# Selection rounds over three of each segment's sorted eight, and the check of the tie flags on GpSimd

### What does this kernel compute?

```python
scores = jnp.einsum('bthd,bghd->bhtg', Q, K) / np.sqrt(DH)      # 4 heads, G = 1601
topv, topi = jax.lax.top_k(scores, K_TOP)                         # K_TOP = 32
probs = jax.nn.softmax(topv, axis=-1)
attn = jnp.zeros_like(scores).at[bi, hi, ti, topi].set(probs)
attn_mean = attn.mean(axis=1)
c_t = jnp.einsum('btg,bgd->btd', attn_mean, V)
```

### What was edited?

The four selection rounds read the three largest of each segment's eight (28x3 candidates) in place of all eight. The other five of each segment (28x5) are scanned once for their eight largest; these are put beside the eight largest that the rounds left over, and one more scan of those 16 gives the last eight of the 32. The mark for ties also covers the case that the 32nd value is not below the 24th. The flags of a step were moved by a DMA into one partition and reduced by five VectorE instructions; now GpSimd compares them and reduces them over partitions twice, to one value for the step and one for each head, and VectorE only reads the values.

```diff
--- before.py
+++ after.py
@@ -37,6 +37,7 @@
 SCALE = float(np.float32(1.0) / np.sqrt(np.float32(DH)))
 PENALTY = 1.0e38
 COUNTED = G - 2 * (TOPK - 1) - 1
+NEAR = 3
 LOWEST = -3.4e38
 
 
@@ -178,7 +179,8 @@
         avg = sb("avg", [P, G])
         wkb = avg[:, 0:NH * DV]
         cand = sb("cand", [P, 2, NSEG, 8])
-        cand2 = sb("cand2", [P, NSEG * 8])
+        cand2 = sb("cand2", [P, NSEG, NEAR])
+        last = sb("last", [P, 16])
         top = sb("top", [P, 2, NH, TOPK])
         etop = sb("etop", [P, NH, TOPK])
         ngmax = sb("ngmax", [P, NH])
@@ -188,9 +190,6 @@
         counts = sb("counts", [P, NH])
         tie = sb("tie", [P, NH])
         flag = sb("flag", [P, NH])
-        flagrow = sb("flagrow", [1, P * NH])
-        headf = sb("headf", [1, NH])
-        anyf = sb("anyf", [1, 1])
         anyi = sb("anyi", [1, 1], I32)
         headi = sb("headi", [1, NH], I32)
         cT = sb("cT", [P, T])
@@ -260,9 +259,9 @@
 
         pen_ready = sem("pen_ready"); wqk_ps = sem("wqk_ps"); wqk_ready = sem("wqk_ready"); v_ps = sem("v_ps")
         v_ready = sem("v_ready"); x1T_ps = sem("x1T_ps"); x1T_ready = sem("x1T_ready"); q_ps = sem("q_ps")
-        q_ready = sem("q_ready"); s_ps = sem("s_ps"); s_ready = sem("s_ready"); flags_ready = sem("flags_ready")
+        q_ready = sem("q_ready"); s_ps = sem("s_ps"); s_ready = sem("s_ready"); flags_ready = sem("flags_ready"); heads_ready = sem("heads_ready")
         top_found = sem("top_found"); counted = sem("counted"); ties_ready = sem("ties_ready")
-        flags_moved = sem("flags_moved"); top_ready = sem("top_ready"); etop_ready = sem("etop_ready")
+        top_ready = sem("top_ready"); etop_ready = sem("etop_ready")
         ssum_ready = sem("ssum_ready"); lnsum_ready = sem("lnsum_ready"); ebias_ready = sem("ebias_ready")
         prob_ready = sem("prob_ready"); masked_ready = sem("masked_ready"); aT_ps = sem("aT_ps")
         aT_ready = sem("aT_ready"); c_ps = sem("c_ps"); c_ready = sem("c_ready")
@@ -340,10 +339,6 @@
             sp.dma_start(moe_b2[:, :], a["moe_b2"]).then_inc(ld_moe, 16)
             for g in range(END):
                 t, k = divmod(g, NH)
-                if k == 0 and 1 <= t <= B * R:
-
-                    sp.wait_ge(flags_ready, t)
-                    sp.dma_start(flagrow[:, :].rearrange("o (p k) -> o p k", k=NH), flag[:, :]).then_inc(flags_moved, 16)
                 b = g // (NH * R)
                 if values_at(g) and b + 1 < B:
 
@@ -477,8 +472,12 @@
                     pool.wait_ge(ties_ready, t)
                     pool.wait_ge(counted, NH * t)
                     if t >= 2:
-                        pool.wait_ge(flags_moved, 16 * (t - 1))
+                        pool.wait_ge(heads_ready, 2 * (t - 1))
                     pool.tensor_tensor(flag[:, :], counts[:, :], tie[:, :], ALU.add).then_inc(flags_ready, 1)
+                    pool.wait_ge(flags_ready, t)
+                    link(pool.tensor_scalar(flag[:, :], flag[:, :], COUNTED - 0.5, None, ALU.is_lt))
+                    pool.tensor_reduce(anyi[:, :], flag[:, :], mybir.AxisListType.XYZWC, ALU.max).then_inc(heads_ready, 1)
+                    pool.tensor_reduce(headi[:, :], flag[:, :], mybir.AxisListType.C, ALU.max).then_inc(heads_ready, 1)
                 if 1 <= t <= B * R and k == 1:
 
                     pool.wait_ge(lnsum_ready, t)
@@ -1294,9 +1293,6 @@
                 link(nc.vector.tensor_copy(tmask[:, :, :].rearrange("p b r -> p (b r)"), tmask8[:, :]))
                 dve.sem_inc(params_ready, 1)
 
-            def flat(c_):
-                return c_.rearrange("p n e -> p (n e)")
-
             segments = [0] * (TILES + AHEAD)
 
             def segment_max(g, n):
@@ -1316,20 +1312,24 @@
 
                 t, k = divmod(g, NH)
                 tk = top[:, t % 2, k, :]
-                holes = [7]
+                holes = [8]
 
                 def next_chunk():
                     segment_max(g + 1, -(-(NSEG - segments[g + 1]) // holes[0]))
                     holes[0] -= 1
 
-                src = flat(cand[:, g % 2])
-                link(nc.vector.max(tk[:, 0:8], src), True, next_chunk)
-                for j in range(1, 4):
-                    link(nc.vector.match_replace(cand2[:, :], tk[:, 8 * j - 8:8 * j], src, LOWEST), True, next_chunk)
-                    if j == 1 and k == 1 and t >= 1:
-                        summed(t - 1)
-                    src = cand2[:, :]
-                    link(nc.vector.max(tk[:, 8 * j:8 * j + 8], src), True, next_chunk)
+                near, far = cand[:, g % 2, :, 0:NEAR], cand[:, g % 2, :, NEAR:8]
+                link(nc.vector.max(tk[:, 0:8], near), True, next_chunk)
+                link(nc.vector.match_replace(cand2[:, :, :], tk[:, 0:8], near, LOWEST), True, next_chunk)
+                if k == 1 and t >= 1:
+                    summed(t - 1)
+                link(nc.vector.max(tk[:, 8:16], cand2[:, :, :]), True, next_chunk)
+                link(nc.vector.match_replace(cand2[:, :, :], tk[:, 8:16], cand2[:, :, :], LOWEST), True, next_chunk)
+                link(nc.vector.max(tk[:, 16:24], cand2[:, :, :]), True, next_chunk)
+                link(nc.vector.match_replace(cand2[:, :, :], tk[:, 16:24], cand2[:, :, :], LOWEST), True, next_chunk)
+                link(nc.vector.max(last[:, 8:16], far), False)
+                link(nc.vector.max(last[:, 0:8], cand2[:, :, :]), True, next_chunk)
+                link(nc.vector.max(tk[:, 24:32], last[:, :]), True, next_chunk)
                 assert segments[g + 1] == NSEG or g + 1 == TILES
                 dve.sem_inc(top_found, 1)
 
@@ -1342,8 +1342,9 @@
 
                 if t:
                     dve.wait_ge(flags_ready, t)
-                link(TTN(tie[:, :], top[:, t % 2, :, TOPK - 2], top[:, t % 2, :, TOPK - 1], ALU.subtract))
-                TS(tie[:, :], tie[:, :], 0.0, -4.0 * G, ALU.is_equal, ALU.mult).then_inc(ties_ready, 1)
+                link(TTN(tie[:, :], top[:, t % 2, :, TOPK - 2], top[:, t % 2, :, TOPK - 9], ALU.min))
+                link(TTN(tie[:, :], tie[:, :], top[:, t % 2, :, TOPK - 1], ALU.subtract))
+                TS(tie[:, :], tie[:, :], 0.0, -4.0 * G, ALU.is_le, ALU.mult).then_inc(ties_ready, 1)
 
             def exact(t, k):
 
@@ -1362,13 +1363,8 @@
                 dve.drain()
 
             def checked(t):
-                dve.wait_ge(flags_moved, 16 * (t + 1))
-                link(nc.vector.tensor_reduce(headf[:, :], flagrow[:, :].rearrange("o (p k) -> o k p", k=NH), AX, ALU.min))
-                link(TS(headf[:, :], headf[:, :], COUNTED - 0.5, None, ALU.is_lt))
-                link(nc.vector.tensor_copy(headi[:, :], headf[:, :]), False)
-                link(nc.vector.tensor_reduce(anyf[:, :], headf[:, :], AX, ALU.add))
-                link(nc.vector.tensor_copy(anyi[:, :], anyf[:, :]))
-                found = dve.value_load(anyi[0:1, 0:1], min_val=0, max_val=NH)
+                dve.wait_ge(heads_ready, 2 * (t + 1))
+                found = dve.value_load(anyi[0:1, 0:1], min_val=0, max_val=1)
                 with dve.If(found > 0):
                     for k in range(NH):
                         in_head = dve.value_load(headi[0:1, k:k + 1], min_val=0, max_val=1)
```

### What did one profiled run look like?

The page is one execution under the profiler, slowest core; times in us unless marked ns, Lnnn a source line. Parts: engine busy times, 40 slices in busy tenths (PEclk is TensorE's granted clock), DMA queues, the critical chain, the costliest instruction groups (busy, mean ns, idle before and its releaser), DMA issues.

```text
span 764.3 us, 8538 instructions
## 1 busy us (share of the span) xinstructions
PE 510.2 (67%) x2610; PEld 383.1 (50%) x2610; DVE 603.5 (79%) x1965; ACT 403.7 (53%) x662; POOL 146.1 (19%) x143
## 2 busy tenths in 40 slices
PE   2246458446766874584776879857978827695596
PEld 1134336335555542252553667734756726575386
DVE  3989999989988698798969898789897787654322
ACT  1729534236133253667457597477688473940152
POOL 0432013323010000231303313124013024100100
PEclk9758658779789996667697989998989968899689
DMA  7100000000007000000100000100000000000000
GB/s 251 51 0 1 0 0 1 0 0 1 0 4 258 0 1 1 0 1 1 32 2 0 1 0 1 41 0 1 2 0 1 8 0 1 1 1 8 0 1 7
DMA packets 6749, 13.07 MB, mean 17 GB/s; under 512 B 2237, under 2 KB 5418, under 8 KB 6314
## 3 DMA queue, kind: packets, MB, share of 16 engines
q1 hardware_dynamic: 6698, 12.48, 5.1%
HBM read 11.81 MB, written 0.52 MB: 16 GB/s over the span
## 4 chain that ended last, share of the span: by engine, by line
DVE 48%; PE 25%; ACT 12%; issue 9%; POOL 3%; DMA 1%; SPq 1%; DVEq 1%; POOLq 0%; ACTq 0%
DVE cand L1313 6%; PE M L1024 6%; DVE big L1389 6%; PE TT L1013 6%; DVE big L1125 5%; DVE big L1131 4%; DVE big L1118 4%; PE M L936 3%; DVE shared L1105 3%; DVE cand L1328 2%; ACT att L647 2%; PE S L862 2%; ACT big L617 2%; DVE top L1332 2%; POOL rstd L378 2%
## 5 line engine op out<-in xcount | busy, mean ns | idle before, releaser
L862 PE MATMUL S<-ctxT,QT 97*128 97x512 f32 (+1 forms) x256 | 113.4, 592 | 43.6 <-ACT big L617 32.5
L1313 DVE MAX8 cand<-big 128x8 f32<-128x57 f32 (+1 forms) x896 | 126.4, 202 | 1.2 <-ACT big L617 1.2
L862 PEld LDWEIGHTS S<-ctxT,QT 97*128 97x128 f32 x256 | 53.3, 218 | 105.3 <-issue 62.2
L785 PE MATMUL S<-early,sel 96*128 96x256 bf16 x128 | 25.7, 340 | 90.0 <-DVEq L1133 61.5
L547 ACT ACTIVATE big<-big,a_neg 128x255 f32<-128x255 f32 x128 | 52.1, 494 | 49.6 <-DVEq L1107 49.6
L795 PE MATMUL M<-big,ident 128*128 128x256 f32 x256 | 75.9, 463 | 3.1 <-DVE big L1131 3.1
L1013 PE MATMUL TT<-x2T,moe_w 128*128 128x256 f32 x256 | 70.4, 424 | 10.6 <-ACT shared L683 10.2
L1125 DVE TENSOR_TENSOR_SCAN big<-big 128x1024 f32<-128x1024 f32 x32 | 71.7, 2283 | 3.4 <-ACT big L547 1.2
L683 ACT ACTIVATE shared<-TT,cols 128x256 f32<-128x256 f32 x128 | 52.2, 472 | 35.3 <-PE TT L1013 34.9
L1024 PE MATMUL M<-moe_w,shared 128*128 128x128 f32 x512 | 64.1, 283 | 9.2 <-DVEq L1490 8.5
L1389 DVE SCALAR_TENSOR_TENSOR big<-big,top,att 128x1601 f32<-128x1601 f32 x32 | 58.9, 1883 | 13.1 <-ACT att L647 11.8
(11 more groups left out here) (254 smaller groups left out, 942.7 us busy)
## 6 DMA issues: line engine op xcount, KB each, us to landing
moe_w<-in_moe_w SPq DMA_DIRECT2D x2, 2048.0 KB
ctxT<-in_ctxT SPq DMA_DIRECT2D x4, 600.4 KB
wts<-in_wts SPq DMA_DIRECT2D x1, 1444.0 KB, 8.1
dft<-in_dft SPq DMA_DIRECT2D x1, 768.0 KB, 10.4
rows<-in_rows SPq DMA_DIRECT2D x1, 644.5 KB, 10.4
xs_<-in_x SPq DMA_DIRECT2D x1, 512.0 KB, 4.4
V<-in_conv SPq DMA_DIRECT2D x1, 512.0 KB, 8.9
idft<-in_idft SPq DMA_DIRECT2D x1, 512.0 KB, 11.7
```

What stands on the lines that cost most here:

```text
L862: mm(S[:, 512 * q:512 * q + w], QT[:, k, r * P:(r + 1) * P], ctxT[:, b % 2, 512 * q:512 * q + w], start=True, stop=True).then_inc(s_ps, 1)
L1313: link(nc.vector.max(cand[:, g % 2, q, :], s[:, t % 2, k, q * SEG:end]), q == NSEG - 1)
```

### How fast was the old version?

| | before |
|---|---|
| time, median of 3 runs | 765.28 us (764.5 to 765.97) |
| the profiled execution: time, span | 766.29 us, 764.3 us |
| granted TensorE clock, mean | 0.837 |
| VectorE busy | 603.5 us (79%), 1965 instructions |
| TensorE matmul busy | 510.2 us (67%) |
| ScalarE busy | 403.7 us (53%) |
| GpSimd busy | 146.1 us (19%), 143 instructions |
| chain that ended last, shares | VectorE 48%, TensorE 25%, ScalarE 12%, issue 9%, GpSimd 3% |

### Faster or slower?

New time over old: 0.9913, so faster.

| | before | after |
|---|---|---|
| time, median | 765.62 us (4 runs, 764.5 to 766.37) | 758.59 us (4 runs, 757.22 to 760.32) |
| ratio | | 0.9913, 95% interval 0.9891 to 0.9936 |
| profiled execution: time, span | 766.29 us, 764.3 us | 760.32 us, 758.5 us |
| granted TensorE clock, mean | 0.837 | 0.829 |
| VectorE busy | 603.5 us | 572.3 us |

The kernel is 7.0 us faster, by 0.9%. VectorE's busy time fell by 31.2 us, so of the work that was taken from it less than a quarter reached the end.

What follows compares the result with a forecast made beforehand. VectorE was taken to set the pace in the attention steps. Rounds (24 us) and check (12 us) spare it about 36 us; 60% kept, 22 us, gives 743 us, range 731 to 758.

Steps and rivals of the forecast that it cites:

- the share that reaches the end: Of about 36 us spared VectorE, 60% or 22 us was to shorten the kernel, the rest turning into waiting.
- The cost of the rounds: Selection rounds on VectorE: seven scans shrink, two are added; net 0.75 us less per tile, 24 us over 32 tiles.
- The cost of the check: Flag check moved to GpSimd: VectorE spared 1.5 us per step after one more tie instruction, 12 us over 8 steps.
- Slow partition reductions: GpSimd reductions take some 5 us each, VectorE waits, layer norms are held up: about 772 us; slower given 0.07.
- another chain: At each change of sequence, 32 us from a GpSimd sum over ScalarE and TensorE to VectorE; VectorE's savings there become waiting.

### Why was the prediction wrong: the share that reaches the end?

The prediction was 743 us (731 to 758), and the kernel took 758.59 us. The direction was right, and the gain, 22 us forecast and 7.0 us measured, was missed threefold.

**The cost of the rounds: right.** Seven scans shrink from 224 to 84 elements; 1.05 ns per element was assumed, and the scans went from 377 to 231 ns. The estimate was 0.75 us of VectorE per tile, net of two added scans. A tile whose four rounds, with the scans between them, took 5.6 us in the chain before (404.23 to 409.85 us) has a counterpart of 4.9 us after (607.75 to 612.62 us).

**The cost of the check: right.** 1.7 us per step were to go, and compare and reductions on GpSimd were to fit into 3.6 us behind the flags. From the last scan to the start of the softmax it was 3.1 us and is 1.4 us, and compare and reductions were done 1.1 us after the flags' end (331.05 to 332.13 us).

**Slow partition reductions, the strongest way to the other side (772 us): did not occur.** The prediction feared some 5 us for each; they took 0.33 and 0.42 us.

**The share that reaches the end: wrong, and this is the step that failed.** The prediction held that VectorE sets the pace, since it is busy nearly without a gap and carries 48% of the chain that ended last. It took a third of each sequence as bound by another chain, and kept 60% of the 36 us that VectorE was to be spared. Only the third was read from the chain; that the rest would pass nearly whole was assumed from how busy VectorE is. It was 7.0 of 36 us, 19% (22% of the 31.2 us by which VectorE's busy time fell). The main cause: a step is set by a circuit through all engines, and most of what VectorE was spared stands beside it. The circuit goes from the masking of the last two heads on VectorE over the sums on GpSimd, or the last head's round and its count on ScalarE, to the transposes and the product with V on TensorE, to ScalarE's copy of the context, and only then, in ScalarE's order, to the exponentials of the next step's top 32. The first round and the check of each step run while TensorE works on that product or ScalarE on what stands behind the copy, so they can end earlier without anything starting earlier. The numbers:

- One more VectorE scan of 1.83 us in each of 8 steps made the changed kernel 2.8 us slower when it stood ahead of the reading of the flags, and 14.3 us slower ahead of the masking of the third head. In the traces the product with V ahead of the last of these exponentials then started 2.5 and 12.4 us later.
- With the check alone changed, the kernel took 767.18 us, a ratio of 1.0005 (0.9985 to 1.0024), for 12 us less of VectorE's busy time. With the rounds alone changed it took 760.04 us, a ratio of 0.9926 (0.9902 to 0.9951), so nearly all of the gain is the rounds'.
- The start of the softmax on VectorE ran ahead of the kernel before by 5.0 us in the first step and by 14.0 us in the last. The exponentials behind it on ScalarE were also 5.0 us ahead in the first step, where no context precedes them, and only 9.0 us in the last: seven steps, each to be spared 4.5 us by the prediction's count, gave 4.0 us together.
- Already in the kernel before, the exponentials of the top 32 followed the copy of the context at the distances that they keep after the change (5.75, 7.9 or 10.8 us, within 0.2 us) in six of seven steps. What lies between is other work in ScalarE's order. In three of these steps VectorE had started the softmax 5.5 to 8.9 us earlier. There the reading of the flags was off the path before anything was taken from it.

**What became of the rest.** Part of it is waiting of VectorE: for exponentials 11.8 us before and 18.8 after, for the exponentials of the top 32 2.0 and 8.2, for the experts' products 10.2 and 19.7. Part meets a second way of nearly the same length: once the fourth head's round ended earlier, a copy of ScalarE waited for GpSimd's two sums of 3.02 us, and at the last step these sums stand on the chain that ended last. With them cut to 64 columns the changed kernel took 753.49 us, 5.1 us less, while the kernel before did not gain from it (769.28 us). How much of the 5.1 us is the sums' own is open, as in that run TensorE also ran at the full clock in two places of the circuit where it had run at 0.50 and 0.58.

**The clock: a smaller term, left out of the prediction.** From the last exponentials of a top 32 to the end, work that the change does not touch, the profiled executions took 111.6 us before and 114.8 us after, at a granted clock of 0.88 and 0.86. So 9.0 us ahead became 5.8 us in those two executions. Two places of this stretch show it (chain, start us, length us, the same sixteen matmuls each); before:

```profile
667.27 2.02 PE M L1024 x16
...
713.90 2.06 PE TT L978 x16
```

after:

```profile
658.42 3.40 PE M L1023 x16
...
706.54 3.71 PE TT L977 x16
```

The lead is 8.85 us at the first pair, 7.36 us at the second, and 5.7 us behind it: the two groups ran at a granted clock of 0.56 and 0.53, so mostly at the lower of the two levels (1.2 in place of 2.4 GHz), where it was 1.00 before, and took 1.4 and 1.65 us more. It is not the accident of one execution. The stretch took 111.6 us also with the check alone changed, and 114.3 to 114.8 us in all four profiled executions with the new rounds and full sums. What makes the clock fall there stays open.

The clock also moved single steps ahead of that stretch (seven, counted from one start of these exponentials to the next), in both directions. The 26 matmuls of the product with V took 3.17 us at a granted clock of 1.00. They took 5.8 and 4.8 us in the second and fifth step before (clock 0.52 and 0.64), and 4.8 and 5.3 us in the first and seventh after (0.64 and 0.58). In the third step after, sixteen matmuls took 3.77 us at 0.50 where they had taken 2.05 at 1.00; a copy of ScalarE waited 3.42 us for the scores behind them, and the step was 1.8 us longer than before. Summed over these places the change lost some 1 to 2 us more than it got back, an estimate from these rows, and the mean granted clock between the first and the last exponentials of a top 32 was 0.85 in both. With the 3.2 us of the last stretch that is 4 to 5 us of the 29 that did not come through, so the clock is not the main cause.

**What stays open.** Which of the four heads' rounds the gain came from, and which stood beside the circuit, was not run one by one. Nor was another order on ScalarE (exponentials of the top 32 ahead of the context's copy), which the circuit suggests as the next thing to change.

### What carries over to other kernels?

An engine that is busy 80% of the time can still have most of its work off the path. Before summing what it is spared, follow the result of each part to the first instruction on another engine that needs it, and look what else that instruction waits for, its own engine's order included: here VectorE started the softmax (`ngmax`) 5.5 to 8.9 us before ScalarE's exponentials (`etop`) already in three steps of the kernel before. The cheapest test is to add a known piece of work at the place in question: 14.6 us of added scans cost 2.8 us at one place and 14.3 us at another. And where the difference of two kernels is a few us, compare the same matmuls in both traces before naming a cause, as the lower clock can fall on another place.

### What did the hardware show?

- A reduction of 128x4 over partitions on GpSimd took 0.33 us (all to one value) and 0.42 us (one for each column), launched one behind the other. The Trainium skill, GPSIMD Engine Reference, section "Cross-partition — where GPSIMD wins", gives 247,699 ns for a reduction of 128x2048 along the partitions; by the time per column that is an estimate of 0.48 us for four. The measured 0.42 us is near it.
- Tiny VectorE instructions can take as long as a large one of GpSimd. Beside a sum of GpSimd a tie instruction on 128x4 elements took 1.17 us, and a product on 128x2 took 2.80 us, both with two inputs; timeline of the changed kernel:

```profile
327.19 3.02 POOL L496 TENSOR_TENSOR avg<-avg,big 128x1601 f32<-128x1601 f32 x1
...
329.05 1.17 DVE L1345 TENSOR_TENSOR tie<-top 128x4 f32<-128x4 f32 x1 [0.18 <-DVE cand L1309]
...
624.19 2.88 DVE L1347 TENSOR_SCALAR tie<-tie 128x4 f32<-128x4 f32 x1
...
652.41 3.02 POOL L491 TENSOR_TENSOR avg<-big 128x1601 f32<-128x1601 f32 x1 [6.46 <-DVE big L1385]
652.45 0.17 DVE L1460 RECIPROCAL wtop<-wtop 128x2 f32<-128x2 f32 x1
652.65 2.80 DVE L1461 TENSOR_TENSOR wtop<-wtop 128x2 f32<-128x2 f32 x1
```

Both end with GpSimd's sum (330.22 and 330.21, 655.45 and 655.43 us). So does the `tensor_scalar` with one input at 624.19 us (the sum ran from 624.02 to 627.05 us), which took 0.17 us in the other seven steps; the reciprocal at 652.45 us, with one input, took its usual 0.17 us beside the sum. The scans of 57 elements (`MAX8`) ran on unharmed beside the sums. The Trainium skill, SBUF — State Buffer, section "SBUF: two separate sides", says that a VectorE instruction with two SBUF inputs and a GpSimd instruction that reads SBUF contend for a shared pair of ports, and that the one that starts first holds it for its whole instruction. The two-input rows agree.
